# VectorE updates the residual directly behind the convolution; the low halves of the next rows and GpSimd's second gate half move back

## The chip, the cores and the metric

The kernel runs on one core of one Trainium2 chip. The metric is the device time of one launch in microseconds (us): 684.01 as the median of 3 runs (683.05 to 684.18). The profile below is of one further execution.

The five engines work side by side, each through its own list of instructions in order, and wait for each other through counting semaphores. The trace calls them PE (TensorE, matrix products), DVE (VectorE), ACT (ScalarE), POOL (GpSimd) and SP (SyncE, which here only issues DMAs).

## The reference, cut to what matters

The program is a small language model: four blocks of a gated, convolved recurrence over 8 x 256 tokens of width 192 (the tower), then an attention layer and a mixture of experts. The change touches the tower alone. One block of it is

```python
h = _layernorm(x, g, bt)
uv = h @ Wi.T + bi
u, v = (uv[..., :D], uv[..., D:])
uc = _dwconv_causal(u, cw, cb)            # 4 taps along the sequence
delta = jax.nn.softplus(uc @ wd.T + bd_)
Bm = uc @ wB.T + bB_
Cm = uc @ wC.T + bC_
y = _selective_scan(uc, delta, Bm, Cm)    # h = h * exp(-delta) + uc * Bm;  y = sum(h * Cm)
y = y * jax.nn.sigmoid(v)
return x + (y @ wo.T + bo)
```

for `B, S, D, L = 8, 256, 192, 4`.

## The kernel before, in words

**Tiling.** The 2048 tokens are cut into four chunks of 512 (`NC = 4`, two sequences each). X, the residual, stays in SBUF for the whole tower as [128 tokens, 16 tiles, 192]; everything between is transposed, [channels, 512 tokens], with the 192 channels as a half of 128 and one of 64 (`h` = 0 and 1). Four layers by four chunks make `STEPS = 16` steps, and the loops of all engines run over `i` = 0 to 17.

**Precision.** Each product is made of float32r parts: a rounded high half and the low rest (`hhi`/`hlo`, `uchi`/`uclo`, `sghi`/`sglo`, `whi`/`wlo`). `five` (line 185) is the five matmuls of one product. ScalarE writes the high halves. The low halves are differences: VectorE makes those of the normalised rows (`dve_hlo`, line 636, reading the transposed rows from PSUM) and of the weights (`low_w`, lines 236 and 242); GpSimd makes those of the convolution (`low_conv`: `uclo` line 312, the tail of `uchi` line 317) and of the gate (`low_gate`: `sglo` line 301, the tail of `sghi` line 303). "Gate halves" and "conv halves" below are these pairs.

**A software pipeline.** In step i each engine works on several stages at once:

- VectorE: convolution i (line 826, six instructions, three taps by two channel halves), low halves of the rows i+1 (`dve_hlo`), residual update X of step i-2 (line 848, four instructions), statistics of the rows i+2 (`dve_ln`, `st` line 624 and `mv` line 629), then for step i-1 `inp` (line 864), the scan (line 873) and `hc` (line 883), and in most steps a piece of the next layer's weight low halves (`wlo`).
- GpSimd: both gate halves i, first conv half i, the factors of the layernorm i+2 (`pool_rs`: `ve`, `nm`, `rs`, `nb`, lines 274 to 279), second conv half i, and the bias onto X (`add_bout`, line 324).
- ScalarE: u and the first tap of the convolution (lines 544 and 548), the two sigmoids, `hhi` of the rows i+1 (line 432), the high half of the gate (`sghi`, line 571), y of step i-2 (line 580), the high half of the convolution (`uchi`, line 585), a weight conversion, the decay (line 601), and last the normalised rows `xn` i+2 (`act_ln`, line 416), which wait for `nb`.
- TensorE: u and v of step i with the transposes of the rows i+1 between them, the sums and outputs of step i-2, the four products of step i-1.

What sets the order is the order in which the code is written, engine by engine. Since ScalarE takes `xn` i+2 ahead of u i+1, there is a ring: statistics (VectorE), `nb` (GpSimd), `xn`, u and first tap (ScalarE), convolution, X and statistics again (VectorE), once per step.

**Operands.** The convolution reads two SBUF tensors, so do the scan and the weight low halves; `dve_hlo`, X, `inp` and `hc` read one operand from PSUM and one from SBUF, the statistics read one from SBUF. GpSimd's low halves and `add_bout` read two SBUF tensors.

Of the kernel before, what the change touches and what calls it, by code (L numbers as in the profile page):

```python
# [4 lines left out]
F32 = mybir.dt.float32  # L5
F32R = mybir.dt.float32r
I32 = mybir.dt.int32
ALU = mybir.AluOpType
# [3 lines left out]
P = 128  # L12
# [5 lines left out]
DB = D - P  # L18
# [21 lines left out]
STEPS = LAYERS * NC  # L40
# [8 lines left out]
def blocks(nc, A, out, keep):  # L49

    with ExitStack() as ctx:
        at = [0]

        def sb(name, shape, dt=F32):
            size = 4
            for n in shape[1:]:
                size *= n
            t = nc.alloc_sbuf_tensor_at(name, shape, dt, offset=at[0])
            at[0] += (size + 31) // 32 * 32
            return t  # L60
# [46 lines left out]
        sig = sb("sig", [P, H2, CH]), sig1  # L107
# [52 lines left out]
        s = {}  # L160
# [86 lines left out]
        def _(pl):  # L247
# [20 lines left out]
            def pool_rs(j):  # L268
                pl.wait_ge(s["dv_mv"], TPC * (j + 1))
                if j >= 2:  # L270
                    pl.wait_ge(s["ac_xn"], TPC * (j - 1))
                if j >= 1:
                    pl.wait_ge(s["pl_nb"], j)
                pl.tensor_scalar(ve[:], mv[:, :, 1], EPS, None, ALU.add).then_inc(s["pl_ch"], 1)
                pl.wait_ge(s["pl_ch"], j + 2)
                pl.tensor_scalar(nm[:], mv[:, :, 0], -1.0, None, ALU.mult).then_inc(s["pl_rs"], 1)
                pl.tensor_tensor(rs[:, j % 2, :], ve[:], mhalf[:, 0:TPC], ALU.pow).then_inc(s["pl_rs"], 1)  # L277
                pl.wait_ge(s["pl_rs"], 2 * j + 2)
                pl.tensor_tensor(nb[:, j % 2, :], nm[:], rs[:, j % 2, :], ALU.mult).then_inc(s["pl_nb"], 1)  # L279
# [12 lines left out]
                pl.tensor_tensor(lnx[:, 1, c], lnx[:, 0, c], mhalf[:, 0:TPC], ALU.pow).then_inc(s["pl_lx"], 1)  # L292


            def low_gate(i):
                p = i % 2
                pl.wait_ge(s["ac_sghi"], i + 1)
                if i >= 3:
                    pl.wait_ge(s["pe_o"], 2 * (i - 2))
                hi, lo = sghi[:, i % 3], sglo[:, i % 3]  # L300
                pl.tensor_tensor(lo, sig[p][:, 0, :], hi[:, 0, :].bitcast(F32), ALU.subtract).then_inc(s["dv_sglo"], 1)  # L301
                pl.wait_ge(s["dv_sglo"], 2 * i + 1)
                pl.tensor_tensor(hi[DB:P, 1, :], sig[p][0:DB, 1, :], hi[0:DB, 1, :].bitcast(F32), ALU.subtract).then_inc(s["dv_sglo"], 1)
                pl.wait_ge(s["dv_sglo"], 2 * i + 2)

            def low_conv(i):
                p = i % 2
                pl.wait_ge(s["ac_uchi"], i + 1)
                if i >= 2:
                    pl.wait_ge(s["pe_c"], 2 * (i - 1))  # L310
                hi, lo = uchi[:, p], uclo[:, p]
                pl.tensor_tensor(lo, uc[:, p, 0, :], hi[:, 0, :].bitcast(F32), ALU.subtract).then_inc(s["dv_uclo"], 1)
                if i >= 2:
                    pool_rs(i + 2)
                    pl.wait_ge(s["pl_nb"], i + 3)
                pl.wait_ge(s["dv_uclo"], 2 * i + 1)
                pl.tensor_tensor(hi[DB:P, 1, :], uc[0:DB, p, 1, :], hi[0:DB, 1, :].bitcast(F32), ALU.subtract).then_inc(s["dv_uclo"], 1)
                pl.wait_ge(s["dv_uclo"], 2 * i + 2)

            def add_bout(i):  # L320
                pl.wait_ge(s["ac_xn"], TPC * (i + 1))
                pl.wait_ge(s["dw_b"], 16 * (i // NC + 1))
                xx = X[:, TPC * (i % NC):TPC * (i % NC + 1), :]
                pl.tensor_tensor(xx, xx, bout[:].unsqueeze(1).broadcast_to([P, TPC, D]), ALU.add).then_inc(s["bou"], 1)  # L324

            for i in range(STEPS):
                if i == 0:
                    low_conv(0)
                    pool_rs(2)
                    low_gate(0)  # L330
                if i == 9:
                    pl.memset(iavg[:, 0:P], 0.0).then_inc(s["pl_f"], 1)
                    pl.wait_ge(s["pl_f"], 1)
                    pl.affine_select(out=iavg[:, 0:P], in_=iavg[:, 0:P], compare_op=ALU.not_equal, fill=1.0, base=0,
                                     pattern=[[-1, P]], channel_multiplier=1).then_inc(s["pl_f"], 1)
                    pl.wait_ge(s["pl_f"], 2)
                    avg = iavg[:, P:]
                    pl.memset(avg, 1.0 / MN).then_inc(s["pl_f"], 1)
                    pl.wait_ge(s["pl_f"], 3)
                    pl.affine_select(out=avg, in_=avg, compare_op=ALU.is_ge, fill=0.0, base=0,  # L340
                                     pattern=[[-MN, NS // MN]], channel_multiplier=1).then_inc(s["pl_f"], 1)
                    pl.wait_ge(s["pl_f"], 4)
                    pl.affine_select(out=avg, in_=avg, compare_op=ALU.is_ge, fill=0.0, base=MN - 1,
                                     pattern=[[MN, NS // MN]], channel_multiplier=-1).then_inc(s["pl_f"], 1)
                if i == 1:
                    pool_rs(3)
                    pl.wait_ge(s["pl_nb"], 4)
                    low_conv(1)
                    low_gate(1)
                    add_bout(0)  # L350
                    add_bout(1)
                elif i >= 2:
                    low_gate(i)
                    low_conv(i)
                    add_bout(i)
            pl.wait_ge(s["dv_phi"], 2)
            pl.tensor_tensor(rz1[:, 1:2], rz1[:, 0:1], mhalf[:, 0:1], ALU.pow).then_inc(s["pl_f"], 1)
# [61 lines left out]
        def free_h(e, j):  # L419

            if j - 2 < STEPS:
                e.wait_ge(s["pe_v"], j - 1)
            else:
                e.wait_ge(s["pe_av"], 2 * (j - 1 - STEPS))
# [193 lines left out]
        def dve_ln(dv, j):  # L618

            c = j % NC  # L620
            for t in range(TPC):
                if j >= NC:
                    dv.wait_ge(s["dv_x"], TPC * (j - NC) + t + 1)
                dv.bn_stats(st[:, t, :], X[:, TPC * c + t, :]).then_inc(s["dv_st"], 1)
            for t in range(TPC):
                dv.wait_ge(s["dv_st"], TPC * j + t + 1)
                if j >= 1:
                    dv.wait_ge(s["pl_nb"], j)
                dv.bn_aggr(mv[:, t, :], st[:, t, :]).then_inc(s["dv_mv"], 1)

        def dve_hlo(dv, j):
            for h in range(H2):
                dv.wait_ge(s["ac_hhi"], 2 * j + h + 1)
                if h == 0 and j >= 2:
                    free_h(dv, j)
                dv.tensor_tensor(hhi[P - DB:P, j % 2, 1, :] if h else hlo[:, j % 2, :], TP[h][0:PH[h], :],  # L636
                                 hhi[0:PH[h], j % 2, h, :].bitcast(F32), ALU.subtract).then_inc(s["dv_hlo"], 1)
# [131 lines left out]
        def _(dv):  # L769
# [45 lines left out]
            for i in range(STEPS + 2):  # L815
                l, c, p = i // NC, i % NC, i % 2
                if i < STEPS:
                    for h in range(H2):
                        for k in range(1, KC):
                            if k == 1:  # L820
                                dv.wait_ge(s["ac_tap"], 2 * i + h + 1)
                            else:
# [2 lines left out]
                            o = uc[r, p, h, :].rearrange("p (b s) -> p b s", b=BPC)  # L825
                            dv.scalar_tensor_tensor(out=o, in0=u[r, p, h, :, k:k + S], scalar=pc[r, l, h, W1 + k - 1:W1 + k],  # L826
                                                    in1=o, op0=ALU.mult, op1=ALU.add).then_inc(s["dv_conv"], 1)
                if i <= STEPS:
                    dve_hlo(dv, i + 1)
                if i == 0:  # L830
                    norm_first(2)
# [17 lines left out]
                                                in1=xx, op0=ALU.mult, op1=ALU.add).then_inc(s["dv_x"], 1)  # L849
                if i:  # L850
                    dve_ln(dv, i + 2)
                if i == STEPS:
                    dv.wait_ge(s["pl_f"], 6)
                    dv.tensor_scalar(slots1[:], slots1[:], rz1[:, 1:2], RD, ALU.mult, ALU.mult).then_inc(s["dv_phi"], 1)
# [1102 lines left out]
```

## Time and profile before

| | us |
|---|---|
| median of 3 runs | 684.01 (683.05 to 684.18) |
| the profiled execution | 684.82 |
| its span, first to last instruction | 683.1 |
| busy: PE / DVE / ACT / POOL | 615.9 / 453.3 / 371.1 / 291.6 |

The tower takes the first 300 us or so of the span. Busy time says how long an engine had an instruction at work, whatever that instruction waited for inside the engine or its memory port. A timeline row gives start, duration, engine, line, operation, what it writes and reads, how many like instructions it merges, and in brackets the engine's idle time before it with what ended it. Shapes are partitions x elements. The granted clock of TensorE over the span was 0.99 of full speed.

### The profile page before, as it was taken

To read this page: it belongs to the slowest core of one execution; us is meant where nothing else is said; L and a number is where in the kernel's file an instruction comes from. 1 tells how busy PE (TensorE), PEld (TensorE's weight loads), DVE (VectorE), ACT (ScalarE), POOL (GpSimd) and SP (SyncE) were. 2 spreads that over 40 slices of the span, in tenths; PEclk is the share of its full clock that TensorE was granted. 3 is DMA by queue.
4 is the path that set the end of the run, shared out by engine and by line. 5 is a ranking of instruction groups with operands and counts; after the bars stand their busy time and mean duration, and the time that the engine had idled before them with its cause. 6 is when DMAs were issued, how large, how long until landed. Compare 5 with 4: busy or idle time off the path is not lost.

```text
span 683.1 us, 11919 instructions
## 1 busy us (share of the span) xinstructions
PE 615.9 (90%) x4270; PEld 537.1 (79%) x4270; DVE 453.3 (66%) x1069; ACT 371.1 (54%) x944; POOL 291.6 (43%) x286
## 2 busy tenths in 40 slices
PE   4898889998999999988878887988999999999997
PEld 4676767777777777777878787657888999999997
DVE  6889999899889988866756555455776333333334
ACT  2765766667677766356647887454665322222220
POOL 7866667677876666746654221121000011111110
PEclk9989999999999999999999999999999999999999
DMA  3900011001100000000002000254200699999973
GB/s 86 279 5 13 0 30 36 12 1 30 36 13 3 4 1 1 0 1 1 1 1 71 0 1 1 71 139 165 91 2 1 204 292 327 301 317 324 332 233 110
DMA packets 24498, 60.41 MB, mean 88 GB/s; under 512 B 5544, under 2 KB 13088, under 8 KB 24440
## 3 DMA queue, kind: packets, MB, share of 16 engines
q1 hardware_dynamic: 20048, 54.88, 24.8%
q0 software_dynamic: 4128, 4.57, 3.1%
q8 instruction: 34, 0.56, 0.3%
q10 hardware_dynamic: 264, 0.20, 0.1%
q14 instruction: 24, 0.20, 0.1%
HBM read 54.88 MB, written 1.57 MB: 83 GB/s over the span
## 4 chain that ended last, share of the span: by engine, by line
PE 41%; DVE 21%; ACT 15%; POOL 12%; issue 8%; DMA 1%; DVEq 0%; POOLq 0%; ACTq 0%
PE mm L1840 8%; PE op L1858 7%; DVE uc L826 5%; PE mm L1846 5%; PE mm L185 5%; ACT xn L416 4%; POOL nb L279 3%; DVE X L848 2%; POOL rs L277 2%; ACT uc L548 2%; ACT u L544 2%; PE op L1826 1%; DVE YN L1589 1%; PE op L185 1%; PE op L1828 1%
## 5 line engine op out<-in xcount | busy, mean ns | idle before, releaser
L1685 DVE SCALAR_TENSOR_TENSOR ac<-mm,b1b,gl 128x128 f32<-128x128 f32 x128 | 36.1, 345 | 90.0 <-ACT gl L1552 90.0
L826 DVE SCALAR_TENSOR_TENSOR uc<-u,pc,uc 128x512 f32<-128x512 f32 (+1 forms) x96 | 81.6, 864 | 21.0 <-ACT uc L548 18.7
L1455 POOL DMA_DIRECT2D oall<-osb x30 | 20.9, 696 | 174.9 <-DVE osb L1677 174.9
L1552 ACT ACTIVATE gl<-mm,b1b 128x128 f32<-128x128 f32 x128 | 36.6, 368 | 97.6 <-PE mm L1846 97.6
L416 ACT ACTIVATE xn<-X,nb,rs 128x192 f32<-128x192 f32 x80 | 37.2, 536 | 74.8 <-POOL nb L279 74.8
L185 PE MATMUL mm<-uchi,whi_z 128*128 128x512 f32 (+1 forms) x160 | 64.4, 403 | 4.3 <-ACT dec L601 4.3
L185 PE MATMUL mm<-uchi,wlo_z 128*128 128x512 f32 (+1 forms) x160 | 63.6, 398 | 0.0
L1840 PE MATMUL mm<-sl2T,w1b 128*128 128x128 f32 x512 | 62.5, 275 | 0.0
L1840 PEld LDWEIGHTS mm<-sl2T,w1b 128*128 128x128 f32 x512 | 61.2, 192 | 0.2
L1858 PE MATMUL op<-w2b,ac 128*128 128x192 f32 x256 | 50.2, 339 | 0.2 <-DVE ac L1685 0.2
L301 POOL TENSOR_TENSOR sglo<-sig,sghi 128x512 fp32r<-128x512 f32 x16 | 22.0, 1373 | 56.1 <-ACT sghi L571 56.0
L1858 PEld LDWEIGHTS op<-w2b,ac 128*128 128x128 f32 x256 | 40.7, 189 | 4.3 <-DVE ac L1685 0.7
L185 PE MATMUL mm<-hhi,whi_u 128*128 128x512 f32 x96 | 40.5, 422 | 3.3 <-DVE hhi L636 2.2
L185 PEld LDWEIGHTS mm<-uchi,whi_z 128*128 128x128 f32 (+1 forms) x160 | 28.5, 178 | 13.1 <-ACT dec L601 5.1
L185 PE MATMUL mm<-hhi,wlo_u 128*128 128x512 f32 x96 | 38.7, 403 | 0.0
L936 PE MATMUL tp<-ident,xn 128*128 128x128 f32 (+1 forms) x160 | 21.7, 279 | 17.5 <-ACT xn L416 17.4
L324 POOL TENSOR_TENSOR X<-X,bout 128x768 f32<-128x768 f32 x16 | 36.7, 2297 | 1.2
L1846 PE MATMUL mm<-sl2T,w1b 64*128 64x128 f32 x512 | 37.2, 285 | 0.0
L873 DVE TENSOR_TENSOR_SCAN hs<-dec,inp 128x1028 f32<-128x1028 f32 x16 | 36.8, 2300 | 0.6
L936 PEld LDWEIGHTS tp<-ident,xn 128*128 128x128 f32 (+1 forms) x160 | 16.6, 126 | 24.8 <-ACT xn L416 24.6
L185 PEld LDWEIGHTS mm<-uchi,wlo_z 128*128 128x128 f32 (+1 forms) x160 | 28.5, 178 | 9.2 <-issue 0.4
L1846 PEld LDWEIGHTS mm<-sl2T,w1b 64*128 64x128 f32 x512 | 31.1, 187 | 3.9
(295 smaller groups left out, 1714.9 us busy)
## 6 DMA issues: line engine op xcount, KB each, us to landing
w1b<-w SPq DMA_DIRECT2D x32, 768.0 KB, 8.5
w2b<-w SPq DMA_DIRECT2D x32, 384.0 KB, 4.7
wsl<-wsl SPq DMA_DIRECT2D x8, 576.0 KB
b2b<-b SPq DMA_DIRECT2D x32, 96.0 KB, 6.8
oall<-osb POOLq DMA_DIRECT2D x30, 96.0 KB, 7.3
wst_z<-wz SPq DMA_DIRECT2D x4, 576.0 KB, 3.9
wst_u<-wu SPq DMA_DIRECT2D x4, 384.0 KB, 3.6
out<-X SPq DMA_DIRECT2D x8, 192.0 KB, 1.9
```

The source lines that it names most:

```text
L185: r = pe.matmul(dst, x if rows else w, w if rows else x, start=(n == 0), stop=(n == 4))
L301: pl.tensor_tensor(lo, sig[p][:, 0, :], hi[:, 0, :].bitcast(F32), ALU.subtract).then_inc(s["dv_sglo"], 1)
L324: pl.tensor_tensor(xx, xx, bout[:].unsqueeze(1).broadcast_to([P, TPC, D]), ALU.add).then_inc(s["bou"], 1)
L416: ac.activation(xn[:, j % 2, t, :], X[:, TPC * c + t, :], ACT.Identity, bias=nb[:, j % 2, t:t + 1], scale=rs[:, j % 2, t:t + 1]).then_inc( ...
L826: dv.scalar_tensor_tensor(out=o, in0=u[r, p, h, :, k:k + S], scalar=pc[r, l, h, W1 + k - 1:W1 + k], in1=o, op0=ALU.mult, op1=ALU.add).then ...
L873: dv.tensor_tensor_scan(flat(hs), flat(dec), flat(inp), 0.0, ALU.mult, ALU.add).then_inc(s["dv_scan"], 1)
L936: r = pe.transpose(TP[h][0:PH[h], t * P:(t + 1) * P], xn[:, j % 2, t, h * P:h * P + PH[h]], ident[:])
L1552: ac.activation(gl[:, n % 2, c, :], MM[2 * (n % 2) + 1][:, c * P:(c + 1) * P], ACT.Gelu_apprx_tanh, bias=b1b[:, k, HID // P + c:HID // P + ...
L1685: dv.scalar_tensor_tensor(out=ac2[:, n % 2, c, :], in0=MM[2 * (n % 2)][:, c * P:(c + 1) * P], scalar=b1b[:, k, c:c + 1], in1=gl[:, n % 2, ...
L1840: pe.matmul(MM[2 * (n % 2) + half][:, cs], w1b[n][:, half * HID + c * P:half * HID + (c + 1) * P], x[:, 0], start=(c == 0), stop=False)
L1846: r = pe.matmul(MM[2 * (n % 2) + half][:, cs], w1b[n][rows, 2 * HID + c * P:2 * HID + (c + 1) * P], x[rows, 1], start=False, stop=(c == HI ...
L1858: r = pe.matmul(OP[n % 2][:, 0:D], ac2[:, n % 2, c, :], w2b[n][:, c, :], start=(c == 0), stop=(c == 3))
```

## The change

On VectorE, for steps 2 to 15, `dve_hlo(i + 1)` moves from behind the convolution to behind X and the statistics, ahead of `inp`. On GpSimd, for the same steps, the two gate halves are parted: the first stays ahead of the conv halves, the second goes behind them, ahead of `add_bout`. No instruction is added or removed; the other three engines keep their lists.

```diff
-            def low_gate(i):
+            def low_gate(i, parts=(0, 1)):
                 ...
                 hi, lo = sghi[:, i % 3], sglo[:, i % 3]
-                pl.tensor_tensor(lo, sig[p][:, 0, :], hi[:, 0, :].bitcast(F32), ALU.subtract).then_inc(s["dv_sglo"], 1)
-                pl.wait_ge(s["dv_sglo"], 2 * i + 1)
-                pl.tensor_tensor(hi[DB:P, 1, :], sig[p][0:DB, 1, :], hi[0:DB, 1, :].bitcast(F32), ALU.subtract).then_inc(s["dv_sglo"], 1)
-                pl.wait_ge(s["dv_sglo"], 2 * i + 2)
+                if 0 in parts:
+                    pl.tensor_tensor(lo, sig[p][:, 0, :], hi[:, 0, :].bitcast(F32), ALU.subtract).then_inc(s["dv_sglo"], 1)
+                    pl.wait_ge(s["dv_sglo"], 2 * i + 1)
+                if 1 in parts:
+                    pl.tensor_tensor(hi[DB:P, 1, :], sig[p][0:DB, 1, :], hi[0:DB, 1, :].bitcast(F32), ALU.subtract).then_inc(s["dv_sglo"], 1)
+                    pl.wait_ge(s["dv_sglo"], 2 * i + 2)
                 ...
                 elif i >= 2:
-                    low_gate(i)
+                    low_gate(i, (0,))
                     low_conv(i)
+                    low_gate(i, (1,))
                     add_bout(i)
                 ...
-                if i <= STEPS:
+                if i < 2 or i == STEPS:
                     dve_hlo(dv, i + 1)
                 ...
                 if i:
                     dve_ln(dv, i + 2)
+                if 2 <= i < STEPS:
+                    dve_hlo(dv, i + 1)
```

VectorE's list in step 4, before. `hlo` and `hhi` of line 636 are the low halves of the next rows, `hs` is the scan:

```order
L826 SCALAR_TENSOR_TENSOR uc<-u,pc,uc 128x512 x3
L826 SCALAR_TENSOR_TENSOR uc<-u,pc,uc 64x512 x3
L636 TENSOR_TENSOR hlo<-tp,hhi 128x512
L636 TENSOR_TENSOR hhi<-tp,hhi 64x512
L848 SCALAR_TENSOR_TENSOR X<-op,y,X 128x192 x4
L624 BN_STATS st<-X 128x6 x4
L629 BN_AGGR mv<-st 128x2 x4
L864 SCALAR_TENSOR_TENSOR inp<-mm,pc,uc 64x2x256
L864 SCALAR_TENSOR_TENSOR inp<-mm,pc,uc 128x2x256
L873 SCALAR_TENSOR_TENSOR hs<-dec,inp 128x1028
```

The same place of the changed kernel, whose lines stand one to five higher:

```order
L829 SCALAR_TENSOR_TENSOR uc<-u,pc,uc 128x512 x3
L829 SCALAR_TENSOR_TENSOR uc<-u,pc,uc 64x512 x3
L851 SCALAR_TENSOR_TENSOR X<-op,y,X 128x192 x4
L627 BN_STATS st<-X 128x6 x4
L632 BN_AGGR mv<-st 128x2 x4
L639 TENSOR_TENSOR hlo<-tp,hhi 128x512
L639 TENSOR_TENSOR hhi<-tp,hhi 64x512
L869 SCALAR_TENSOR_TENSOR inp<-mm,pc,uc 64x2x256
L869 SCALAR_TENSOR_TENSOR inp<-mm,pc,uc 128x2x256
L878 SCALAR_TENSOR_TENSOR hs<-dec,inp 128x1028
```

The pair of low halves stands three groups later: between the statistics and `inp`, where it puts two instructions between `mv` and the scan.

GpSimd's list of one step, before:

```order
L301 TENSOR_TENSOR sglo<-sig,sghi 128x512
L303 TENSOR_TENSOR sghi<-sig,sghi 64x512
L312 TENSOR_TENSOR uclo<-uc,uchi 128x512
L274 TENSOR_SCALAR ve<-mv 128x4
L276 TENSOR_SCALAR nm<-mv 128x4
L277 TENSOR_TENSOR rs<-ve,mhalf 128x4
L279 TENSOR_TENSOR nb<-nm,rs 128x4
L317 TENSOR_TENSOR uchi<-uc,uchi 64x512
L324 TENSOR_TENSOR X<-X,bout 128x768
```

and changed:

```order
L302 TENSOR_TENSOR sglo<-sig,sghi 128x512
L314 TENSOR_TENSOR uclo<-uc,uchi 128x512
L274 TENSOR_SCALAR ve<-mv 128x4
L276 TENSOR_SCALAR nm<-mv 128x4
L277 TENSOR_TENSOR rs<-ve,mhalf 128x4
L279 TENSOR_TENSOR nb<-nm,rs 128x4
L319 TENSOR_TENSOR uchi<-uc,uchi 64x512
L305 TENSOR_TENSOR sghi<-sig,sghi 64x512
L326 TENSOR_TENSOR X<-X,bout 128x768
```

The second gate half now stands behind `nb`, so `add_bout` stands one large instruction further behind `nb` than before.

## Rows read from the trace of the kernel before

**Rows 1.** Busy time of the engines from the statistics of step 3 to those of step 15

```profile
core 0: us, PE busy (x) PEld busy (x) DVE busy (x) ACT busy (x) POOL busy (x), PEclk, DMA share, GB/s
86.36:276.18 189.82, 175.30 (x1003) 144.79 (x1002) 171.05 (x315) 129.75 (x213) 132.13 (x113) 1.00 0.05 15
```

**Rows 2.** Waits of PE, and DVE's convolution group (last: idle, releaser), same stretch

```profile
PE tp L936 <- ACT xn L416: 14.0, 12, 1.6
L826 DVE SCALAR_TENSOR_TENSOR uc<-u,pc,uc 128x512 f32<-128x512 f32 (+1 forms) x72 | 55.7, 787 | 17.2 <-ACT uc L548 15.5
```

**Rows 3.** Timeline of DVE in step 4: start us, us, what

```profile
101.82 0.36 DVE L629 BATCH_NORM_AGGREGATE mv<-st 128x2 f32<-128x6 f32 x4
102.10 1.37 DVE L864 SCALAR_TENSOR_TENSOR inp<-mm,pc,uc 64x512 f32<-64x512 f32 x2
103.50 2.30 DVE L873 TENSOR_TENSOR_SCAN hs<-dec,inp 128x1028 f32<-128x1028 f32 x1
105.84 1.40 DVE L883 SCALAR_TENSOR_TENSOR hc<-mm,pc,hs 128x512 f32<-128x512 f32 x2
107.17 0.74 DVE L236 TENSOR_TENSOR wlo_z<-wst_z,whi_z 128x576 fp32r<-128x576 f32 x1
109.16 1.00 DVE L826 SCALAR_TENSOR_TENSOR uc<-u,pc,uc 128x512 f32<-128x512 f32 x1 [1.25 <-ACT uc L548]
```

**Rows 4.** Timeline of POOL in the same step, and one undisturbed nb later

```profile
102.27 0.23 POOL L274 TENSOR_SCALAR ve<-mv 128x4 f32<-128x4 f32 x1
...
103.89 1.90 POOL L279 TENSOR_TENSOR nb<-nm,rs 128x4 f32<-128x4 f32 x1
105.87 1.28 POOL L317 TENSOR_TENSOR uchi<-uc,uchi 64x512 fp32r<-64x512 f32 x1
107.23 2.37 POOL L324 TENSOR_TENSOR X<-X,bout 128x768 f32<-128x768 f32 x1
...
306.81 0.20 POOL L279 TENSOR_TENSOR nb<-nm,rs 128x4 f32<-128x4 f32 x1
```

**Rows 5.** Timeline of POOL: add_bout with DVE idle, and the gate half of step 2

```profile
60.52 1.62 POOL L303 TENSOR_TENSOR sghi<-sig,sghi 64x512 fp32r<-64x512 f32 x1
...
265.65 1.83 POOL L324 TENSOR_TENSOR X<-X,bout 128x768 f32<-128x768 f32 x1
```

**Rows 6.** Timeline of DVE and POOL where a gate half meets the convolution

```profile
77.40 0.75 DVE L826 SCALAR_TENSOR_TENSOR uc<-u,pc,uc 128x512 f32<-128x512 f32 x1
...
80.41 1.88 DVE L826 SCALAR_TENSOR_TENSOR uc<-u,pc,uc 64x512 f32<-64x512 f32 x1
...
80.45 1.30 POOL L301 TENSOR_TENSOR sglo<-sig,sghi 128x512 fp32r<-128x512 f32 x1 [5.10 <-ACT sghi L571]
```

**Rows 7.** Timeline of DVE in step 15, where nothing meets the convolution

```profile
267.57 4.54 DVE L826 SCALAR_TENSOR_TENSOR uc<-u,pc,uc 128x512 f32<-128x512 f32 x6 [1.92 <-ACT uc L548]
272.04 0.68 DVE L636 TENSOR_TENSOR hlo<-tp,hhi 128x512 fp32r<-128x512 f32 x1
...
273.46 1.39 DVE L848 SCALAR_TENSOR_TENSOR X<-op,y,X 128x192 f32<-128x192 f32 x4
...
275.82 0.36 DVE L629 BATCH_NORM_AGGREGATE mv<-st 128x2 f32<-128x6 f32 x4
```

**Rows 8.** Timeline of PE: first u product of step 4, released by inp

```profile
87.79 0.47 PE L185 MATMUL mm<-hhi,whi_u 128*128 128x512 f32 x1 [0.51 <-DVE inp L864]
```

**Rows 9.** Timeline of ACT from the end of step 4 into step 5

```profile
105.83 1.86 ACT L416 ACTIVATE xn<-X,nb,rs 128x192 f32<-128x192 f32 x4 [4.29 <-POOL nb L279]
107.60 0.67 ACT L544 ACTIVATE u<-mm,pc 128x512 f32<-128x512 f32 x1
...
112.81 1.05 ACT L571 CAST sghi<-sig 128x1024 fp32r<-128x1024 f32 x1
```

**Rows 10.** Timeline of DVE and POOL in the attention: a short scan with and without company

```profile
298.53 1.67 DVE L670 TENSOR_TENSOR_SCAN cum<-fg,lim 128x514 f32<-128x514 f32 x1 [4.26 <-POOL fg L371]
...
298.51 1.51 POOL L374 TENSOR_SCALAR eqk<-eqk 128x512 f32<-128x512 f32 x1
...
312.22 1.23 DVE L670 TENSOR_TENSOR_SCAN cum<-fg,lim 128x514 f32<-128x514 f32 x1 [0.77 <-POOL fg L368]
```

## The prediction

> **What bounds the kernel now.** I read the share of busy time first, then the waits, then the timelines of one step engine by engine. From the end of the statistics of step 3 to that of step 15 is 189.82 us, twelve steps of 15.82 us. PE is busy for 175.30 of it and DVE for 171.05 [rows 1]. Neither is full: PE waits 14.0 us in twelve waits for `xn`, DVE 15.5 us ahead of the convolution for ScalarE's first tap [rows 2]. Both waits have one origin, the ring statistics, `nb`, `xn`, u, first tap, convolution, low halves, X, statistics. PE stands 14.6 us per step (175.3 / 12) and DVE about 14.3, so the tower is a ring with two nearly full engines beside it.
>
> The row to stop at is `nb`. It works on 128x4 and takes 0.20 us alone, but 1.90 in the tower [rows 4]: it starts at 103.89 and ends at 105.79, in the same hundredth as the scan that began at 103.50 and took 2.30 [rows 3]. `add_bout` takes 1.83 alone [rows 5] and 2.37 where `wlo_z` started 0.07 us ahead of it [rows 3, 4]. The other way round, a convolution instruction takes 0.75, but 1.88 where GpSimd's gate half ran from 80.45 to 81.75 [rows 6]: it ended 0.54 behind that, and the one at 109.16 ended 0.56 behind `add_bout`. So in this kernel a DVE and a POOL instruction that each read two SBUF tensors take turns, whole instructions at a time, and a DVE one ends some 0.55 behind the POOL one it met. The instructions with a PSUM operand show none of this. That turn-taking is what I price the move by.
>
> **Part 1: low halves behind the statistics.** Set 0 at the end of `mv`, with step 4 as the example (102.18).
>
> - The ring loses 1.40 us (hlo 272.04 to X 273.46) [rows 7].
> - `inp` moves from 0 to 1.4 and the scan from 1.32 to 2.72. `nb` starts at 1.71 as before (103.89), now ahead of the scan, and ends at 1.91 instead of 3.61. The ring is 1.7 shorter again.
> - Nothing on PE waits for the low halves where they are now: u of the next step has to wait for `inp` anyway [rows 8], and that ends at 2.7.
>
> Together some 3.1 us leave a ring of 15.8. The ring is no longer what binds; what binds is the fuller engine.
>
> **Part 2: what GpSimd now meets.** `uchi` runs from 1.99 to 3.27 [rows 4]. The scan, issued at 2.72, gets its turn 0.20 ahead of that end (0.75 - 0.55), at 3.07, and ends at 5.37: 0.35 lost. The second gate half, issued at 3.35, has to let the scan pass and takes 5.26 to 6.54, beside `hc`, which has a PSUM operand: nothing lost. `add_bout` follows at 6.62 and runs to 8.45. `hc` frees DVE for the weight half at 6.74 (5.37 + 1.37) [rows 3], which, behind `add_bout`, ends at 8.45 + 0.55 = 9.00 instead of 7.49: 1.51 lost. Without a weight half (step 14) the first convolution instruction meets it in the same way. Before, `add_bout` stood beside `hc` and in DVE's idle time, where it cost 0.25 at most of these steps (the 1.00 at 109.16).
>
> **Part 3: the first gate half in the convolution.** ScalarE has `nb` at 1.91, but u needs PE's product, which starts 0.14 behind `inp` (87.79 against 87.65) [rows 8] and takes five matmuls, about 1.4: u at 4.3. From u to the end of `sghi` is 6.26 (107.60 to 113.86) [rows 9], so the gate is there at 10.5. DVE, full, begins the convolution at 9.04 and would end at 13.6. GpSimd's `sglo` slips between two convolution instructions at 10.6, as at 80.45, and costs 1.88 - 0.75 = 1.13. Before, it started as the convolution ended. X follows at 14.65, `mv` ends at 17.4, and `uclo` (15.9 to 17.2, behind the conversion that waits for the convolution) doesn't hold up `ve`.
>
> So a step with `wlo_z` goes from 15.82 to about 17.4, though its ring got shorter: DVE never idles and loses 0.35 + 1.51 + 1.13 = 3.0 us to turns.
>
> **The sum.** DVE's own work in the twelve steps is 189.8 - 15.5 (waits for the tap) - 2.7 (72 convolution instructions at 787 ns instead of 750) [rows 2, 6] = 171.6. With 12 x 3.0 = 36.0 it is 207.6: +17.8. Step 2 gives some back: its gate half (1.62) [rows 5] no longer stands in the convolution (-1.0), the low halves of step 3 leave the stretch (-1.4), a wait ahead of `awlo` goes (-0.5, an estimate), against one scan turn and one `add_bout` turn (+1.9); the gate half of step 3 cost 1.13 already [rows 6]. Sum -1.3 with small overlaps, an estimate. From step 15 on DVE comes 16.5 us late, with it X and what is computed from X, all that follows. 684.82 + 16.5 = 701.3 for the profiled execution; that lay 0.8 above the median, so 700.5. I say **700 us**, 2.3% slower.
>
> **Bounds of the unknown terms.** `add_bout` turn: between 0 (if it fell beside `hc`) and 1.63 (1.83 - 0.20); I take 1.51, as both issue times come out of rows. `sglo` turn: 0 (if DVE kept its turn through the row of six) or 1.13; I take 1.13, seen once in exactly this pair. Scan turn: no row shows a scan behind a POOL instruction with two tensors. The nearest is the short scan of the attention: 1.67 beside `eqk`, which began 0.02 ahead, against 1.23 alone [rows 10], 0.44 of a possible 1.3. By that third the term is 0.12 and the total 2.8 us less, 697.7. I take 0.35, since `eqk` reads one tensor and `uchi` two, as in the pairs that block in full. Against the gate half I hold no gain: the pair `sghi`, `hc` costs nothing.
>
> The Trainium skill (SBUF — State Buffer, "SBUF: two separate sides") calls the port pair that DVE and GpSimd share an exclusive lock: whichever starts first has it for the whole instruction, and the other blocks fully. For the short scan beside `eqk` the trace disagrees, 0.44 and not 1.3. By the page's rule the scan term would be the full 0.35 and the time 700.5; by the trace's row 697.7. The rule speaks against this change: GpSimd is let loose at the moment at which DVE has only two-tensor instructions left.
>
> **Rivals.**
>
> 1. *The ring opens and PE binds.* If DVE's work came out at 14.3 with turns below 0.3 per step, PE's 14.6 would be the period: 12 x 14.6 = 175.3 instead of 189.8, -14.5, with step 2 about 669 us. For it: 3.1 us do leave the ring, and both waits of rows 2 go. Against it: rows 3, 4 and 6. It is the other side of my forecast and decides by one quantity: the turns per step must sum to under 1.5 (15.8 - 14.3), half of what I count.
> 2. *The first gate half doesn't slip in.* DVE keeps its turn through the convolution. Then 1.13 goes from each step: 12 x 1.13 = 13.6 less, 686.9 us, slower by 0.4%. For it: ahead of a longer row of DVE instructions POOL may lose; against it, the convolution's instructions wait for one another, which left the gap at 80.41.
> 3. *Balance.* Turns near 1.5 per step, or ring and engines shift so that `add_bout` falls beside `hc`: 207.6 - 12 x 1.5 = 189.6, with step 2 about 682.5 to 685 us.
> 4. *More turns than I count.* The second gate half, too, meets a weight half or the convolution (12 x 1.1 = 13 more): 713 us. Against it: its turn falls beside `hc` with 0.2 us to spare.
>
> **Chances.** Forecast 0.60, rival 1 0.14, rival 2 0.11, rival 3 0.08, rival 4 0.07. The forecast's own range is 693 to 706. The range runs from 685, which takes in rival 2, to 708. A measurement of this kernel can tell about 0.2% (1.4 us) from no change. Faster takes rival 1 and a third of rival 3, 0.16; same 0.05; slower 0.79.
>
> **What the profile of the changed kernel would show.** `nb` at 0.20 to 0.3 us instead of 1.90: part 1 right. `add_bout` at 1.83, ended about 0.55 ahead of the end of a weight half or first convolution instruction that takes over 2 us: the second turn. The six convolution instructions in one row at about 5.7 with `sglo` inside: the third. The scan at 2.4 to 2.7: the first. DVE's wait for the first tap gone and a PE wait for `inp` of some 2 to 3 us per step in its place. The forecast is wrong if DVE still waits for the tap in most steps, if the convolution keeps 0.75 per instruction while `sglo` runs, or if PE has no wait left in the tower.

## The result and the profile after

The changed kernel takes 697.89 us (median of 4 runs, 697.5 to 698.3) where the kernel before, on the same chip, takes 684.1: a ratio of 1.0195, 95% interval 1.0173 to 1.0217: slower, by some 2%. The forecast was 700. Its profiled execution took 698.3, with a span of 696.6.

The page of the changed kernel: busy time, the chain that ended last by engine, and the two DVE groups that grew (busy us, mean ns of one, idle before).

```profile
PE 624.5 (90%) x4270; PEld 539.7 (77%) x4270; DVE 480.4 (69%) x1069; ACT 373.4 (54%) x944; POOL 299.8 (43%) x286
...
PE 39%; DVE 38%; ACT 10%; issue 8%; POOL 3%; DMA 1%; DVEq 0%; ACTq 0%; POOLq 0%
...
L829 DVE SCALAR_TENSOR_TENSOR uc<-u,pc,uc 128x512 f32<-128x512 f32 (+1 forms) x96 | 102.5, 1081 | 6.0 <-ACT uc L551 3.7
...
L878 DVE TENSOR_TENSOR_SCAN hs<-dec,inp 128x1028 f32<-128x1028 f32 x16 | 41.5, 2596 | 0.6
```

No instruction was added, yet DVE is busy 27 us longer (480.4 against 453.3). The stretch of [rows 1], from the statistics of step 3 to those of step 15, in the changed kernel:

```profile
core 0: us, PE busy (x) PEld busy (x) DVE busy (x) ACT busy (x) POOL busy (x), PEclk, DMA share, GB/s
84.34:288.58 204.24, 182.37 (x1008) 145.90 (x1009) 200.74 (x315) 132.45 (x215) 143.08 (x113) 0.99 0.05 14
```

It takes 204.24 us instead of 189.82, 17.0 per step, and DVE is busy for 98% of it instead of 90%. As many DVE instructions as before, 315, are at work 29.7 us longer. DVE's groups in exactly that stretch say which ones:

```profile
L829 DVE SCALAR_TENSOR_TENSOR uc<-u,pc,uc 128x512 f32<-128x512 f32 (+1 forms) x72 | 78.9, 1110 | 1.7
L878 DVE TENSOR_TENSOR_SCAN hs<-dec,inp 128x1028 f32<-128x1028 f32 x12 | 31.6, 2635 | 0.4
...
L242 DVE SCALAR_TENSOR_TENSOR wlo_u<-wst_u,pc,whi_u 128x384 fp32r<-128x384 f32 x4 | 5.5, 1413 | 0.0
```

Undisturbed, a convolution instruction takes 746 ns (the mean in the last experiment below, where nothing meets it): 72 times 364 ns, 26.2 us, too much, of which 3.0 were there before (787 ns in [rows 2]). The scan has 4.0 too much (2635 against 2300 ns, twelve times), the four `wlo_u` 3.2 (604 ns each before). Together that is 33.4 us, 2.8 per step. Every other DVE group is within 0.4 us of before: `X`, `st`, `inp`, `hc` and the next rows' low halves, which have an operand in PSUM or only one in SBUF, but also `wlo_z` and `wlo_o`, which read two SBUF tensors and lose nothing. The idle time ahead of the convolution, 17.2 in [rows 2], is 1.7.

One step of DVE (timeline: start, duration), the place of [rows 3]:

```profile
104.05 2.66 DVE L878 TENSOR_TENSOR_SCAN hs<-dec,inp 128x1028 f32<-128x1028 f32 x1
106.74 1.40 DVE L888 SCALAR_TENSOR_TENSOR hc<-mm,pc,hs 128x512 f32<-128x512 f32 x2
108.07 0.74 DVE L236 TENSOR_TENSOR wlo_z<-wst_z,whi_z 128x576 fp32r<-128x576 f32 x1
108.73 7.00 DVE L829 SCALAR_TENSOR_TENSOR uc<-u,pc,uc 128x512 f32<-128x512 f32 x6
```

and of POOL, the place of [rows 4]:

```profile
103.00 0.20 POOL L279 TENSOR_TENSOR nb<-nm,rs 128x4 f32<-128x4 f32 x1
103.28 1.27 POOL L319 TENSOR_TENSOR uchi<-uc,uchi 64x512 fp32r<-64x512 f32 x1
104.63 3.16 POOL L305 TENSOR_TENSOR sghi<-sig,sghi 64x512 fp32r<-64x512 f32 x1
107.86 3.28 POOL L326 TENSOR_TENSOR X<-X,bout 128x768 f32<-128x768 f32 x1
112.04 1.59 POOL L302 TENSOR_TENSOR sglo<-sig,sghi 128x512 fp32r<-128x512 f32 x1 [0.89 <-ACT sghi L574]
```

`nb` takes 0.20 instead of 1.90, as meant. Then three turns. The scan meets `uchi` (ends 104.55) and takes 2.66. The gate half `sghi`, issued in the scan, waits it out and works beside `hc`. `add_bout` (`X<-X,bout`) is issued at 107.86 but has to let `wlo_z` and the first convolution instruction pass, though its row begins 0.21 ahead of `wlo_z`'s; counted back from its end by the 1.83 that it takes alone [rows 5], it works from about 109.3 to 111.14. `sglo` falls into the convolution at 112.04. The chain that ended last shows the second and third in the lengths of single convolution instructions (0.67 to 0.76 where nothing is in the way; 2.45 is two of them):

```profile
104.05 2.67 DVE hs L878
...
108.81 0.67 DVE uc L829
...
109.51 2.21 DVE uc L829
...
111.74 2.45 DVE uc L829 x2
```

From 101 to 119 every piece of that chain is DVE or the issue gap between two DVE instructions. VectorE is the bound, and it is stretched by turns.

What PE waits for in the tower (us in total, times, longest), where [rows 2] had 14.0 for `xn`:

```profile
PE mm L185 <- DVE inp L869: 12.1, 11, 1.6
PE mm L185 <- ACT dec L604: 11.9, 11, 3.2
```

### The profile page after: what moved, and what is told of

The parts are those of the page before. It is cut to its first block, busy times and chain, and to the rows that moved or that the text cites. A ratio compares the mean times of both kernels' runs of the same rounds, so it can differ in the third digit from the quotient of the medians.

```text
span 696.6 us, 11933 instructions
## 1 busy us (share of the span) xinstructions
PE 624.5 (90%) x4270; PEld 539.7 (77%) x4270; DVE 480.4 (69%) x1069; ACT 373.4 (54%) x944; POOL 299.8 (43%) x286
## 4 chain that ended last, share of the span: by engine, by line
PE 39%; DVE 38%; ACT 10%; issue 8%; POOL 3%; DMA 1%; DVEq 0%; ACTq 0%; POOLq 0%
DVE uc L829 12%; PE mm L1845 8%; PE op L1863 7%; DVE hs L878 5%; PE mm L1851 5%; PE mm L185 3%; DVE inp L869 3%; DVE hc L888 3%; DVE X L851 2%; PE op L185 1%; DVE YN L1594 1%; PE op L1831 1%; DVE hhi L639 1%; ACT dec L604 1%; PE op L1833 1%
## 5 line engine op out<-in xcount | busy, mean ns | idle before, releaser
L829 DVE SCALAR_TENSOR_TENSOR uc<-u,pc,uc 128x512 f32<-128x512 f32 (+1 forms) x96 | 102.5, 1081 | 6.0 <-ACT uc L551 3.7
L185 PE MATMUL mm<-uchi,whi_z 128*128 128x512 f32 (+1 forms) x160 | 66.7, 417 | 12.3 <-ACT dec L604 11.9
L185 PE MATMUL mm<-uchi,wlo_z 128*128 128x512 f32 (+1 forms) x160 | 65.1, 407 | 0.0
L305 POOL TENSOR_TENSOR sghi<-sig,sghi 64x512 fp32r<-64x512 f32 x16 | 47.2, 2949 | 1.3
L588 ACT CAST uchi<-uc 128x1024 fp32r<-128x1024 f32 x16 | 16.8, 1052 | 51.2 <-DVE uc L829 51.2
L326 POOL TENSOR_TENSOR X<-X,bout 128x768 f32<-128x768 f32 x16 | 43.5, 2720 | 1.2
L878 DVE TENSOR_TENSOR_SCAN hs<-dec,inp 128x1028 f32<-128x1028 f32 x16 | 41.5, 2596 | 0.6
L314 POOL TENSOR_TENSOR uclo<-uc,uchi 128x512 fp32r<-128x512 f32 x16 | 21.3, 1332 | 46.2 <-issue 46.1
L185 PEld LDWEIGHTS mm<-hhi,whi_u 128*128 128x128 f32 x96 | 18.6, 193 | 26.8 <-issue 18.6
```

The source lines that it names most:

```text
L185: r = pe.matmul(dst, x if rows else w, w if rows else x, start=(n == 0), stop=(n == 4))
L878: dv.tensor_tensor_scan(flat(hs), flat(dec), flat(inp), 0.0, ALU.mult, ALU.add).then_inc(s["dv_scan"], 1)
```

## The experiments

Periods below are means of the twelve steps from the statistics of step 3 to those of step 15: 15.82 us before, 17.02 after. Edits are against the changed kernel. All medians stand beside 684.5 to 684.6 for the kernel before on the same chip.

### VectorE's move alone

```diff
-                    low_gate(i, (0,))
+                    low_gate(i)
                     low_conv(i)
-                    low_gate(i, (1,))
                     add_bout(i)
```

> VectorE's new order alone; GpSimd keeps both gate halves ahead of the conv halves. Turn-taking theory: nb goes ahead of the scan (about 0.2 us), VectorE is full; per step 14.3 us of its own plus turns for the scan 0.35, for both gate halves inside the convolution 2 x 0.95, for add_bout 0.15 (it now falls beside hc), so 16.6 to 16.7 us against 15.8 before: 692 to 694 us. A second steady state fits the same rules: if nb once falls behind the scan, ScalarE is late, both gate halves come after the convolution and the period stays at 15.7, some 683 us. Rival, that the new order of VectorE is the gain and the parted gate on GpSimd the loss: 669 to 675 us.

Measured: 682.85 (10 runs), ratio 0.9978 (0.9966 to 0.999), period 15.69. The time is that of the expectation's second steady state, near 683, but not for its reason: `nb` takes 0.20 and stays ahead of the scan, and the first gate half does fall into the convolution. The first forecast had the mechanism, and one turn too many. Timeline of POOL, then of DVE, in that kernel:

```profile
103.90 3.71 POOL L326 TENSOR_TENSOR X<-X,bout 128x768 f32<-128x768 f32 x1
111.32 1.72 POOL L302 TENSOR_TENSOR sglo<-sig,sghi 128x512 fp32r<-128x512 f32 x1 [3.71 <-ACT sghi L573]
113.12 1.64 POOL L305 TENSOR_TENSOR sghi<-sig,sghi 64x512 fp32r<-64x512 f32 x1
```

```profile
103.33 2.65 DVE L877 TENSOR_TENSOR_SCAN hs<-dec,inp 128x1028 f32<-128x1028 f32 x1
106.01 1.40 DVE L887 SCALAR_TENSOR_TENSOR hc<-mm,pc,hs 128x512 f32<-128x512 f32 x2
107.34 0.89 DVE L236 TENSOR_TENSOR wlo_z<-wst_z,whi_z 128x576 fp32r<-128x576 f32 x1
108.15 5.44 DVE L828 SCALAR_TENSOR_TENSOR uc<-u,pc,uc 128x512 f32<-128x512 f32 x6
```

`add_bout` is issued in the scan, waits it out and works beside `hc`; it costs `wlo_z` 0.15 instead of 1.4. The second gate half is issued in the last convolution instruction and works beside X, whose other operand is in PSUM. Turns left: 0.35 in the scan, 0.15, 0.90 in the convolution, 1.40 in this step. In the two steps with `wlo_u` both gate halves meet the convolution (6.36 instead of 5.44). So the low halves behind the statistics are worth a little by themselves, 0.2%, and the 2% are lost by what GpSimd's list does there.

### GpSimd's split alone

```diff
-                if i < 2 or i == STEPS:
+                if i <= STEPS:
                     dve_hlo(dv, i + 1)
                 ...
-                if 2 <= i < STEPS:
-                    dve_hlo(dv, i + 1)
```

> GpSimd's parted gate alone; VectorE keeps its order. Turn-taking theory: nb still ends with the scan; the second gate half and add_bout then come behind it, add_bout just as the convolution is ready: 1.5 us lost there, and the later convolution catches the first gate half, 0.95. All of it lies in the ring: about 18.1 us per step, 705 to 713 us, the slowest of all. Rival, GpSimd off the critical path (it idles over 4 us a step): 683 to 685 us.

Measured: 712.81 (4 runs), ratio 1.0423 (1.0395 to 1.045), period 18.0. The waits of DVE in the tower, then POOL's and DVE's timeline:

```profile
DVE uc L829 <- ACT uc L551: 15.4, 12, 1.9
```

```profile
111.12 1.82 POOL L326 TENSOR_TENSOR X<-X,bout 128x768 f32<-128x768 f32 x1
...
123.99 1.90 POOL L279 TENSOR_TENSOR nb<-nm,rs 128x4 f32<-128x4 f32 x1
```

```profile
111.16 7.05 DVE L829 SCALAR_TENSOR_TENSOR uc<-u,pc,uc 128x512 f32<-128x512 f32 x6 [1.25 <-ACT uc L551]
```

Here the ring is still what binds: `nb` stands behind the scan at 1.90 and DVE still waits for the first tap. `add_bout` and `sglo` both fall into the convolution, and since that is a part of the ring, what it takes longer lengthens the step: by its means, 1150 ns against 787 before, 2.2 us for six instructions, which is what the period grew by (18.0 against 15.82). The split alone does most harm; with VectorE's move 15 us of it come back.

### Hold the first gate half until the convolution is done

```diff
+                    pl.wait_ge(s["dv_conv"], 6 * (i + 1))
                     low_gate(i, (0,))
                     low_conv(i)
                     low_gate(i, (1,))
```

> The changed kernel, with GpSimd waiting for the end of the convolution before the first gate half, in steps 2 to 15. Turn-taking theory: the turn inside the convolution goes, 0.95 us a step, 12 steps: 698 - 11.5 = 686 us, convolution instructions at 0.75 but one. Rival, GpSimd's later start delays uclo and nb: 698 us or more.

Measured: 684.27 (10 runs), ratio 1.0000 (0.9987 to 1.0013), period 16.14. Convolution group of DVE and `sglo` group of POOL:

```profile
L830 DVE SCALAR_TENSOR_TENSOR uc<-u,pc,uc 128x512 f32<-128x512 f32 (+1 forms) x72 | 67.0, 944 | 1.7
```

```profile
L302 POOL TENSOR_TENSOR sglo<-sig,sghi 128x512 fp32r<-128x512 f32 x12 | 15.6, 1302 | 45.2 <-DVE uc L830 45.2
```

GpSimd's idle time ahead of `sglo` grows from 14.7 to 45.2 us, and that takes 11.9 us out of the convolution (78.9 to 67.0) and 13.6 out of the time. The scans take 1.4 us longer (2752 against 2635 ns), so 10.5 of the 13.6 come from the twelve steps and 1.9 from the steps ahead of them (82.41 instead of 84.34). The third turn of the forecast is shown, and its price: about 1 us per step.

### Hold it, and put the addition ahead of the second gate half

```diff
+                    pl.wait_ge(s["dv_conv"], 6 * (i + 1))
                     low_gate(i, (0,))
                     low_conv(i)
-                    low_gate(i, (1,))
                     add_bout(i)
+                    pl.wait_ge(s["bou"], i + 1)
+                    low_gate(i, (1,))
```

> As the kernel before this one in the list (GpSimd held until the convolution ends), and add_bout ahead of the second gate half. Turn-taking theory: add_bout falls beside hc (0.15 to 0.2 us lost instead of 1.43), the second gate half meets the convolution instead (0.95 to 1.1): 0.3 us a step less than the held kernel, 682 to 684 us, level with the kernel before. Rival, it is the count of instructions behind nb that matters, not their length: same as the held kernel.

Measured: 680.43 (9 runs), ratio 0.9948 (0.9932 to 0.9963), period 15.86. A little beyond what was expected.

```profile
101.77 3.70 POOL L326 TENSOR_TENSOR X<-X,bout 128x768 f32<-128x768 f32 x1
105.55 1.67 POOL L305 TENSOR_TENSOR sghi<-sig,sghi 64x512 fp32r<-64x512 f32 x1
```

The large addition now works beside `hc`; the smaller gate half takes its place in front of the convolution, whose six instructions take 5.54 in this step: 1.0 lost instead of 1.4 for `add_bout`.

### VectorE's move with the gate halves held together

The first experiment's kernel with the same wait ahead of `low_gate(i)`. Its expectation sets two accounts of that kernel against each other.

> VectorE's new order, both gate halves ahead of the conv halves, and GpSimd held until the convolution ends. Turn-taking theory: from the end of the convolution GpSimd needs sglo, sghi and uclo, 4.1 us, before it takes up ve (mv is there at 2.7), so nb is issued at 5.8 behind a scan issued at 5.4 and ends with it, as in the kernel before: nb 1.8 us on average, 15.7 to 15.8 us a step, 683 to 686 us. Rival, VectorE's order alone keeps nb ahead of the scan: 14.75 us a step, 671 to 674 us.

Measured: 682.82 (10 runs), ratio 0.9981 (0.9967 to 0.9995), period 15.99. POOL and DVE:

```profile
116.46 1.94 POOL L279 TENSOR_TENSOR nb<-nm,rs 128x4 f32<-128x4 f32 x1
```

```profile
116.11 2.30 DVE L878 TENSOR_TENSOR_SCAN hs<-dec,inp 128x1028 f32<-128x1028 f32 x1
```

With both gate halves ahead of the layernorm factors, `nb` comes after the scan has begun and waits it out: 1.94 for a 128x4 operation that takes 0.20. The convolution is clean, but the ring is back and DVE waits 15.4 us for the tap. The wait on the convolution only pays together with the split: 13.6 us there, nothing here (682.82 against 682.85). This is the mechanism that the second steady state of the first experiment was meant to have. The rival, a ring that stays open at 671 to 674, is out.

### The addition made small

`add_bout` adds 8 of its 768 columns in steps 2 to 15; the rest of that bias is left out.

```diff
-                pl.tensor_tensor(xx, xx, bout[:].unsqueeze(1).broadcast_to([P, TPC, D]), ALU.add).then_inc(s["bou"], 1)
+                n = TPC if i < 2 else 1
+                pl.tensor_tensor(xx[:, 0:n, 0:D if i < 2 else 8], xx[:, 0:n, 0:D if i < 2 else 8], bout[:, 0:D if i < 2 else 8].unsqueeze(1).broadcast_to([P, n, D if i < 2 else 8]), ALU.add).then_inc(s["bou"], 1)
```

> The changed kernel with add_bout cut to 8 of 768 elements in steps 2 to 15 (that part of the bias is left out). Turn-taking theory: VectorE no longer loses 1.43 us a step to it: 12 to 14 steps, 698 - 18 = 679 to 681 us. Rival, add_bout is off the path (GpSimd still idles over 3 us a step): 697 to 698 us.

Measured: 676.06 (2 runs), ratio 0.9884 (0.9857 to 0.9911), period 15.42.

```profile
104.02 1.67 POOL L327 TENSOR_TENSOR X<-X,bout 128x8 f32<-128x8 f32 x1
```

```profile
104.22 0.74 DVE L236 TENSOR_TENSOR wlo_z<-wst_z,whi_z 128x576 fp32r<-128x576 f32 x1
104.89 5.44 DVE L830 SCALAR_TENSOR_TENSOR uc<-u,pc,uc 128x512 f32<-128x512 f32 x6
```

The convolution keeps 0.90 of its 2.46, `sglo`'s turn; `add_bout`'s is gone, 1.6 us per step. The direction was as expected and the gain 21.8 instead of some 18; of the rest 2.4 lies ahead of step 3's statistics (81.92 instead of 84.34). Eight columns stand for 1.67 us here: the instruction waited for `wlo_z` and the first convolution instruction together.

### The addition with one input

`add_bout` adds the constant 0.01 instead of the bias: the same 128x768 elements, one SBUF operand, the bias left out.

```diff
-                pl.tensor_tensor(xx, xx, bout[:].unsqueeze(1).broadcast_to([P, TPC, D]), ALU.add).then_inc(s["bou"], 1)
+                pl.tensor_scalar(xx, xx, 0.01, None, ALU.add).then_inc(s["bou"], 1)
```

> The changed kernel with add_bout as an instruction that reads one SBUF tensor (X plus a constant; the bias itself is left out). By the 512 elements in 1.50 us of the attention's one-tensor instruction it should take some 2.2 us. If such an instruction blocks VectorE in full, the turn grows from 1.43 to about 1.8 us: 702 to 704 us. If it costs a third of its length, as beside the short scan, 0.5 to 0.7 us: 687 to 690 us.

Measured: 678.54 (2 runs), ratio 0.992 (0.9893 to 0.9947), period 15.85.

```profile
101.80 3.61 POOL L326 TENSOR_SCALAR X<-X 128x768 f32<-128x768 f32 x1
```

```profile
102.66 5.89 DVE L829 SCALAR_TENSOR_TENSOR uc<-u,pc,uc 128x512 f32<-128x512 f32 x6
...
103.43 1.20 DVE L829 SCALAR_TENSOR_TENSOR uc<-u,pc,uc 128x512 f32<-128x512 f32 x1
```

Full blocking (702 to 704) is out. The convolution takes 5.89, 0.45 more than with the small addition, where the two-input addition costs 1.56 more. The 0.45 lie in the second instruction: 1.20, where the changed kernel has 2.21. It ends at 104.63, 0.78 ahead of the end of the addition (105.41), so these two do not take turns as wholes. A one-input GpSimd instruction costs a two-input DVE one about a third of what a two-input one costs, as in [rows 10]. (Beside `wlo_u` it costs 0.62 where the two-input one costs 1.62.) The time fell below the range given for it (687 to 690): 1.17 us per step are saved on average (14 us), and 4.5 more lie ahead of step 3's statistics (79.85 instead of 84.34). Why the first steps gain that much was not followed up.

### The second gate half on VectorE

The first half held as above, the second taken from GpSimd and given to VectorE behind `hc`.

```diff
                 low_conv(i)
-                low_gate(i, (1,))
                 add_bout(i)
             ...  (VectorE, behind hc)
+                if 2 <= i < STEPS:
+                    dv.wait_ge(s["dv_sglo"], 2 * i + 1)
+                    dv.tensor_tensor(sghi[DB:P, i % 3, 1, :], sig[p][0:DB, 1, :], sghi[0:DB, i % 3, 1, :].bitcast(F32),
+                                     ALU.subtract).then_inc(s["dv_sglo"], 1)
```

> The changed kernel with GpSimd held until the convolution ends, and the second gate half (64x512) given to VectorE, behind hc. Turn-taking theory: VectorE works 0.68 us a step more but loses no whole turn: 14.25 + 0.68 + scan 0.35 + add_bout 0.15 = 15.4 us a step, 12 x 0.5 = 6 us under the kernel with add_bout first: 673 to 676 us, faster than the kernel before by over 1%. Rival, VectorE is full and any work given to it costs in full: 12 x 0.68 = 8 us over the kernel with add_bout first, 688 us.

Measured: **676.94** (6 runs, 675.91 to 678.39), ratio 0.9895 (0.9876 to 0.9914), period 15.55. It computes the whole reference and beats both kernels, the one before by 1.05%. One step of POOL and of DVE:

```profile
99.17 1.28 POOL L319 TENSOR_TENSOR uchi<-uc,uchi 64x512 fp32r<-64x512 f32 x1
100.53 3.70 POOL L326 TENSOR_TENSOR X<-X,bout 128x768 f32<-128x768 f32 x1
110.10 1.30 POOL L302 TENSOR_TENSOR sglo<-sig,sghi 128x512 fp32r<-128x512 f32 x1 [5.87 <-DVE uc L829]
```

```profile
99.82 2.79 DVE L878 TENSOR_TENSOR_SCAN hs<-dec,inp 128x1028 f32<-128x1028 f32 x1
102.64 1.40 DVE L888 SCALAR_TENSOR_TENSOR hc<-mm,pc,hs 128x512 f32<-128x512 f32 x2
104.07 0.70 DVE L894 TENSOR_TENSOR sghi<-sig,sghi 64x512 fp32r<-64x512 f32 x1
104.81 0.76 DVE L236 TENSOR_TENSOR wlo_z<-wst_z,whi_z 128x576 fp32r<-128x576 f32 x1
105.48 4.54 DVE L829 SCALAR_TENSOR_TENSOR uc<-u,pc,uc 128x512 f32<-128x512 f32 x6
```

The convolution is back at 4.54. VectorE does 0.70 more of its own work per step and gets rid of turns worth more than 2; only the scan, now issued in the middle of `uchi`, pays 0.49. The time is 1 us above the range expected.

### The periods beside each other

DVE's own work comes out at (204.24 - 33.4) / 12 = 14.23 us per step, by the three surpluses counted above. The turns per step are counted in the same way in each kernel, over its twelve steps: what the means of the groups have above the undisturbed ones (746 ns for a convolution instruction, 2300 for the scan, 740, 604 and 540 for `wlo_z`, `wlo_u` and `wlo_o`).

| kernel | scan | weight halves | convolution | own + turns | period |
|---|---|---|---|---|---|
| changed | 0.34 | 0.27 | 2.18 | 17.02 | 17.02 |
| VectorE's move alone | 0.33 | 0.12 | 1.00 | 15.68 | 15.69 |
| gate half held | 0.45 | 0.27 | 1.19 | 16.14 | 16.14 |
| held, addition first | 0.50 | 0.29 | 0.83 | 15.85 | 15.86 |
| small addition | 0.34 | 0 | 0.84 | 15.41 | 15.42 |
| addition with one input | 0.34 | 0.10 | 1.15 | 15.82 | 15.85 |
| gate half on VectorE | 0.48 | 0.02 | 0, and 0.71 of work | 15.44 | 15.55 |

The first line is the definition of the 14.23 and proves nothing; the other six come within 0.12 us by it. In the two kernels left out of the table (the split alone, and the move with both halves held) DVE still waits for the first tap, and the account doesn't apply.

## Why the prediction was right, and where it wasn't

**The bound.** The forecast said that the low halves behind the statistics open the ring and that VectorE with its turns becomes the limit. Shown: `nb` at 0.20, the wait for the tap gone, DVE 98% busy, the chain over the step shown all DVE. Taking turns away gives time back (five experiments); a longer list of DVE's own does no harm if it removes one.

**"Own work 171.6."** Measured 204.24 - 33.4 = 170.8. Missed by 0.8.

**"12 x 3.0 = 36.0 of turns."** Measured 33.4, 2.8 per step. This is the term of the sum that was mis-sized, and most of why the stretch grew by 14.4 and not 17.8. By its parts:

- Scan, 0.35 per step: measured 0.335 (2635 - 2300 ns). The alternative of 0.12, carried over from [rows 10], was wrong, since there GpSimd's instruction reads one tensor; the one-input addition shows that third again, 0.45 against 1.45. The rule of the Trainium skill (SBUF — State Buffer, "SBUF: two separate sides") gives the full 0.35 for the scan, and the trace agrees; for one-input GpSimd work it would give the full block, and the experiment disagrees.
- `add_bout`, 1.51 per step "to the weight half": this step failed as told. `wlo_z` keeps 0.74, and so does the first convolution instruction behind it; the second one pays, 1.45 (2.21 - 0.76). The forecast gave the turn to the instruction whose row begins first; here `add_bout` begins 0.21 ahead of `wlo_z` and goes third. Two of the twelve steps, with a pair of `wlo_u`, do lose it to the weight half (2229 ns against 604), with the same 0.21. Over the twelve steps the turn costs 1.47 on average, so the size was near. Why it moves is open (see the last section).
- `sglo`, 1.13 per step: it does slip in, once in every step, at 0.9 to 1.1, in seven of twelve at the fourth convolution instruction. By the difference of the other terms it costs 0.98 per step, which is 1.8 of the 2.6 us that the turns were oversized by. Rival 2 is out. Among the marks to look for I had the six at about 5.7; they take 7.00, since two turns fall there.

**"Step 2 gives 1.3 back, an estimate."** The terms named for it add up to 1.0, and the rest was put down to small overlaps. It gave 2.0: the statistics of step 3 end at 84.34 instead of 86.36. `awlo`, a weight low half in step 2, takes 1.48 instead of 2.48, as `add_bout` no longer stands ahead of it; it now stands ahead of `wlo_u`, the turn that the forecast counted.

**"From step 15 on all that follows comes as late."** It doesn't. Step 15's statistics come 12.4 late, and the X of step 16 13.7 (298.63 against 284.95). On the way to `hc` of step 15, 1.8 us come on top: the low halves moved in step 15 (1.4) and a scan's turn; 0.5 comes back behind it. The sums over that `hc` in the changed kernel:

```profile
295.50 2.90 PE L975 MATMUL mm<-ones,hc 128*128 128x64 f32 x16 [1.96 <-DVE hc L888]
```

They took 2.04 before, at a granted clock of 1.00 (2.4 GHz); here the clock over 293 to 300 is 0.76 of it on average, because PE was at 1.2 GHz from 296.7 on (0.50 over 296.7 to 303), after 1.96 us of waiting for `hc`. That the wait caused the fall wasn't tested. Its price shows: in step 16 DVE waits 2.23 us for a product of PE, where it waited for none before, and the tower's last X, that of step 17, comes 14.6 late (316.89 against 302.33). Behind the tower 1.1 comes back. One place is in the mixture of experts: the kernel before was at a clock of 0.91 from 470 to 490, the changed one at 1.00 from 480 to 500. The rest was not followed up.

So the sum runs 14.4 - 2.0 + 2.2 - 1.1 = 13.5 of span where I had 16.5. The errors (-3.4, -0.7, +2.2, -1.1) partly cancel, and the two behind step 15, neither foreseen, by luck; 700 against 697.89 is closer than its steps.

**"A PE wait for `inp` of 2 to 3 us per step."** Only 12.1 us in eleven steps is for `inp`; a like amount, 11.9, is for the decay of ScalarE. The sum, 2.2 per step, is right and its name half wrong.

**Rivals.** Rival 1 (669 us) needed turns under 0.3 per step for PE to bind. (The 1.5 that the prediction also names for it is the sum at which DVE reaches the old period of 15.8: rival 3, not 669 us.) No kernel came there; the best one is 676.94 with 0.48 and 0.70 of added work. Balance (rival 3) is what the kernel becomes with the gate half held. Rival 4's extra turn of the second gate half doesn't occur: `sghi` works beside `hc`.

**The expectations.** The largest miss was VectorE's move alone (682.85 against 692 to 694). In ten of twelve steps its second gate half costs the convolution nothing, since it comes at the end of it; that the shorter step has moved the two against each other is my reading, not a test. That the time matched the second steady state of that expectation was luck. An instruction's neighbour is set by the period, so the period has to be worked out first and the meetings after it, more than once if they change it.

## What to carry to other kernels

Before moving work between VectorE and GpSimd, list which instructions of each read two SBUF tensors, and lay the two lists on one time axis. Here a meeting of two such instructions cost VectorE up to 1.6 us (`add_bout` ahead of `wlo_u`), while GpSimd's work beside `hc`, which has a PSUM operand, cost it nothing: 1.40 in every kernel. Put the longest GpSimd instruction there; a wait that makes GpSimd idle can pay (13.6 us in the third experiment). A small operation on VectorE can be cheaper than the same one on GpSimd, even where VectorE is the bound: 0.71 of work for a turn of 1.0.

## What the runs showed that I had not expected

- Who gets the next turn stays open. A GpSimd instruction issued at 107.86 was passed by `wlo_z` and the first convolution instruction, which overlap by 0.08 us, and one of 8 columns took 1.67 us at the same place; it comes in at the next boundary, where there is a gap of some 0.03 us. That looks as if VectorE's instructions kept the turn while they overlap. But in the same step `sglo` comes in ahead of the fourth convolution instruction, which overlaps the third (111.74 to 112.49) by 0.08 as well; and in step 6, where `hc` ends at 142.07, `add_bout` comes in ahead of `wlo_u`, with the same 0.21 between the starts as at `wlo_z`. So neither the gap nor the order of the starts decides it by itself. The three rows:

```profile
112.41 1.77 DVE L829 SCALAR_TENSOR_TENSOR uc<-u,pc,uc 64x512 f32<-64x512 f32 x1
...
141.78 2.02 POOL L326 TENSOR_TENSOR X<-X,bout 128x768 f32<-128x768 f32 x1
...
141.99 2.22 DVE L242 SCALAR_TENSOR_TENSOR wlo_u<-wst_u,pc,whi_u 128x384 fp32r<-128x384 f32 x1
```

- A one-input GpSimd instruction of 128x768 lengthened the convolution by 0.45 us, a two-input one of the same shape by 1.56.
- GpSimd's split, harmful by itself (+4.2%), and VectorE's move (-0.2%) together give +2.0%: the same instructions cost more or less as the step's length shifts them against each other.
